# 192 features as 128 + 64 rows, the 64-row rests of two items on the two halves of the array, and a rebuilt opening

## What was changed

Features lie as one chunk of 128 rows and one of 64. The 64-row weights of `q` stand on rows 0 to 63 and those of `k` on rows 64 to 127 of one tile (`wqk`), `v`'s on both halves (the load is issued twice), `w1`'s alternately by item; the transposes write the rest of the features on both halves. Where the partner of an item is next in the list, the two rests are issued first, into two banks, each on its half of the rows, and the 128-row matmuls follow. The bias row goes: its products come out on all 128 rows (`biasb`) and are added on VectorE, whose split of the position terms gets one step more. In the opening, the transposed maxima are written on all 128 rows, so that the item `scale` goes; scaling and rounding is one operation, clipping another that reads the low 16 bits as integers, both on VectorE; ScalarE rounds nothing; text is normalised on VectorE; the norms go tile by tile; the identity is loaded by GpSimd's queue; `posw` and `v`'s weights are moved up in SyncE's queue; `WARM` and the order of the items change.

```diff
-WARM = {("peak",): 9, ("scale",): 3, ("tok", 1): 6, ("vt", 0): 2}
+WARM = {("peak",): 12, ("posg",): 4, ("tok", 1): 4, ("xnT", 0): 2, ("vt", 0): 2, ("xnT", 1): 4, ("vt", 1): 1}
...
-    add("scale", eng="V")
     add("posg", eng="A")
-    for n in range(1, 1 + 2 * B):
+    for n in (1, 2):
         add("tok", n, eng="V")
     add("xnT", 0, eng="A")
     add("vt", 0, eng="A")
+    add("xnT", 1, eng="A")
+    add("vt", 1, eng="A")
+    add("v", 1, 0, eng="A")
+    for n in (3, 4):
+        add("tok", n, eng="V")
+    add("xnT", 2, eng="A")
     add("wa", eng="A")
-    for n in (1, 2):
-        add("xnT", n, eng="A")
-    add("vt", 1, eng="V")
-    add("ta", eng="V")
+    add("v", 2, 0, eng="A")
     for n in (1, 2):
         add("v", n, VH - 1, eng="V")
+    add("ta", eng="V")
     for n in (3, 4):
         add("xnT", n, eng="A")
     add("q", 0, 0, eng="A")
+    add("k", 0, 0, eng="A")
     for n in (3, 4):
         add("v", n, VH - 1, eng="V")
-        add("aT", n - 3, eng="A")
+    for n in (0, 1):
+        add("aT", n, eng="A")
     add("q", 0, 1, eng="A")
+    add("k", 0, 1, eng="V")
     add("aT", 2, eng="V")
-    fill = [("k", 0, 0), ("k", 0, 1), ("v", 1, 0), ("v", 2, 0)]
+    fill = []
     fill += [(kind, 0, p) for p in range(2, PAIRS) for kind in "qk"]
     fill += [(kind, 1, p) for p in range(2) for kind in "qk"]
     for b in range(B):
...
-    rest = [("v", 3, 0), ("v", 4, 0)] + [(kind, 1, p) for p in range(2, PAIRS) for kind in "qk"]
+    rest = [[("v", 3, 0), ("v", 4, 0)]] + [[("q", 1, p), ("k", 1, p)] for p in range(2, PAIRS)]
...
-        if rest and g < G:
-            add(*rest.pop(0))
+        if rest and g % 2 == 0:
+            for it in rest.pop(0):
+                add(*it)
...
+
+
+    kind, key, _ = item
+    if kind == "q":
+        return "k", key
+    if kind == "v" and key[0] % 2 == 1:
+        return "v", (key[0] + 1, key[1])
+    if kind == "f1" and key[1] % 2 == 0:
+        return "f1", (key[0], key[1] + 1)
+    return None
+
+
...
+
+    kind, key, _ = item
+    if kind == "v":
+        return (key[0] - 1) % 2
+    if kind == "f1":
+        return key[1] % 2
+    return int(kind == "k")
+
...
             sp.dma_start(wf, wpat).then_inc(ld["w"], 16)
+            sp.dma_start(posw[:], wpos).then_inc(ld["pos"], 16)
+            sp.dma_start(wv_s[:, 0, 0:HDV], wv).then_inc(ld["wv"], 16)
+            sp.dma_start(wv_s[0:REST, 1, 0:HDV], wv_tail).then_inc(ld["wvt0"], 16)
             sp.dma_start(wqT_s[:], wqT).then_inc(ld["wqT"], 16)
-            sp.dma_start(wv_s[0:KP, :, 0:HDV], wv).then_inc(ld["wv"], 16)
+            sp.dma_start(wv_s[REST:TP, 1, 0:HDV], wv_tail).then_inc(ld["wvt1"], 16)
             sp.dma_start(wq_s[:], wq).then_inc(ld["wq"], 16)
+            sp.dma_start(wqk_s[:], wqk).then_inc(ld["wqk"], 16)
             sp.dma_start(colv[:], cols).then_inc(ld["cols"], 16)
...
         def _(pool):
-            nc.gpsimd.memset(ones[:], 1.0).then_inc(ones_set, 1)
-            nc.gpsimd.memset(neghalf[:], -0.5).then_inc(ones_set, 1)
+            pool.dma_start(idf[:], ident).then_inc(ld["id"], 16)
+            nc.gpsimd.memset(neghalf[:], -0.5).then_inc(neghalf_set, 1)
...
-            pool.wait_ge(ones_set, 2)
-            root(0)
-            pool.wait_ge(rstd_ready, 1)
-            nc.gpsimd.tensor_scalar(xn[:, 0, :], h[:, 0, :], meanvar[:, 0, 0:1], rstd[:, 0:1],
-                                    ALU.subtract, ALU.mult).then_inc(text_normed, 1)
-            nc.gpsimd.memset(qz[:], 0.0).then_inc(zeroed, 1)
-            wait_zeroed(pool, "qz")
-            root(1)
-            root(2)
-            pool.wait_ge(rstd_ready, 3)
+            pool.wait_ge(neghalf_set, 1)
+            for nth in range(4):
+                root(nth)
...
             act.dma_start(xf[:, 1, :], xpat[:, 1, :]).then_inc(ld["x1"], 16)
-            act.dma_start(idf[:], ident).then_inc(ld["id"], 16)
             act.dma_start(h[0:B * NT, 0, :], txt.rearrange("b n d -> (b n) d")).then_inc(ld["txt"], 16)
-            act.dma_start(posw[:], wpos).then_inc(ld["pos"], 16)
             act.dma_start(tokb[:], tok_b.partition_broadcast(TP)).then_inc(ld["tokb"], 16)
...
-
-            act.wait_ge(x_shifted, 1)
-            nc.scalar.activation(w8, wf, ACT.Copy, bias=-ROUND).then_inc(x_rounded, 1)
-            for b in range(B):
-                act.wait_ge(x_shifted, 2 + b)
-                nc.scalar.activation(x8[:, :, b * NP:(b + 1) * NP], xf[:, :, b * NP:(b + 1) * NP], ACT.Copy,
-                                     bias=-ROUND).then_inc(x_rounded, 1)
             for i, (kind, key, eng) in enumerate(items):
...
-                    src = bank[:, 0:KT * H * NB].rearrange("p (k f) -> p k f", k=KT)
-                    nc.scalar.activation(wv_s[0:KP, :, HDV:], src[0:KP], ACT.Copy, scale=DK ** -0.5)
-                    last = nc.scalar.copy(wv_s[BIAS:BIAS + 1, 0, HDV:], src[BIAS:BIAS + 1, 0, :])
+                    src = bank[:, 0:3 * H * NB].rearrange("p (k f) -> p k f", k=3)
+                    nc.scalar.activation(wv_s[:, :, HDV:], src[:, 0:2, :], ACT.Copy, scale=DK ** -0.5)
+                    last = nc.scalar.copy(biasb[:], src[:, 2, :])
                 elif kind == "k":
...
-                nc.vector.tensor_reduce(peaks[:, k:k + 1], xf[:, k, :], AX_X, ALU.max,
-                                        apply_absolute_value=True).then_inc(peak_found, 1)
-            dve.wait_ge(peak_found, KT)
-            nc.vector.tensor_tensor(peaks[:, 2:3], peaks[:, 0:1], peaks[:, 1:2], ALU.max).then_inc(peak_found, 1)
+            nc.vector.tensor_reduce(peaks[:, 0:1], early[0:KP, 0:KT * BP], AX_X, ALU.max,
+                                    apply_absolute_value=True).then_inc(peak_found, 1)
             dve.wait_ge(ld["w"], 16)
-            nc.vector.tensor_reduce(peaks[:, 3:4], early[0:KP, KT * BP:KT * BP + KT * D], AX_X, ALU.max,
+            nc.vector.tensor_reduce(peaks[:, 1:2], early[0:KP, KT * BP:KT * BP + KT * D], AX_X, ALU.max,
                                     apply_absolute_value=True).then_inc(peak_found, 1)
...
-            dve.wait_ge(ld["txt"], 16)
-            wait_zeroed(dve, "h")
...
+            def divide_round(n):
+                part, _, _, of = pieces[n]
+                nc.vector.tensor_scalar(part, part, scales[0:KP, 4 + of:5 + of], ROUND, ALU.mult,
+                                        ALU.add).then_inc(x_rounded, 1)
+
+            def clip(n):
+                _, integers, part8, _ = pieces[n]
+                dve.wait_ge(x_rounded, n + 1)
+                nc.vector.tensor_scalar(part8, integers, QMAX, -QMAX, ALU.min, ALU.max).then_inc(x_clipped, 1)
...
+                    last = nc.vector.tensor_reduce(scales[:, 0:2], bank[:, 0:2 * KP].rearrange("p (s n) -> p s n", s=2),
                                                    AX_X, ALU.max)
-                elif kind == "scale":
-                    last = nc.vector.tensor_copy(scales[:], bank[:, 0:3])
...
-                    src = bank[0:rows, c0:c0 + H * NB].rearrange("p (h f) -> p h f", f=NB)
                     part = a3[0:rows, n]
                     rest = arow[0:rows, n]
-                    nc.vector.tensor_copy(part[:, :, 0:NB], src).then_inc(a_step, 1)
                     if kind == "v":
                         empty_v(nc.vector.tensor_copy, dve, *key, bank)
-                    dve.wait_ge(a_step, 3 * n + 1)
-                    last = nc.vector.tensor_tensor(rest, src, part[:, :, 0:NB], ALU.subtract)
+                    last = nc.vector.tensor_tensor(rest, bank[0:rows, c0:c0 + H * NB].rearrange("p (h f) -> p h f", f=NB),
+                                                   biasb[0:rows].rearrange("p (h f) -> p h f", f=NB), ALU.add)
...
-                    nc.vector.reciprocal(srow[:, 4:6], srow[:, 2:4]).then_inc(scale_found, 1)
-
-                    dve.wait_ge(ln_step, ln[0])
-                    ln_done(nc.vector.bn_aggr(meanvar[:, 0, :], stats[:, 0, :]))
-                    nc.vector.tensor_scalar(vareps[:, 0:1], meanvar[:, 0:1, 1], EPS, None, ALU.add).then_inc(var_ready, 1)
-                elif kind == "scale":
-                    wait_emptied(dve, "scale")
-                    pieces = [(wf, 1)] + [(xf[:, :, b * NP:(b + 1) * NP], 0) for b in range(B)]
-
-                    def divide(src, s):
-                        nc.vector.tensor_scalar(src, src, scales[0:KP, s:s + 1], QMAX, ALU.mult,
-                                                ALU.min).then_inc(x_scaled, 1)
-
-                    def shift(n):
-                        dve.wait_ge(x_scaled, n + 1)
-                        src = pieces[n][0]
-                        nc.vector.tensor_scalar(src, src, -QMAX, ROUND, ALU.max, ALU.add).then_inc(x_shifted, 1)
-
-                    divide(*pieces[0])
-                    divide(*pieces[1])
-                    shift(0)
-                    shift(1)
-                    divide(*pieces[2])
-                    shift(2)
-                elif kind == "tok" and key[0] == 2:
-                    wait_emptied(dve, "tok", 2)
```

(174 more changed lines are left out.)

110 lines of the change are left out of this document (48 added, 62 removed).

## The program it belongs to

```python
s = maximum(max(abs(v)), 1e-8) / 127; fake_quant(v) = round(clip(v / s, -127, 127)) * s
h = concat([fake_quant(patches) @ fake_quant(w).T + b, txt])          # 2 x 288 x 192
n = layernorm(h)
q, k, v = n @ Wq, n @ Wk, n @ Wv              # 8 heads, 64 wide (q, k) and 96 wide (v)
logits = (q/8 + content_bias) @ k.T + relative_shift((q/8 + pos_bias) @ (mask_embed @ Wpos).T)
h = h + softmax(logits) @ v @ Wout + bout
h = h + gelu(layernorm(h) @ W_in.T + b_in) @ W_out                    # 192 -> 768 -> 192, exact gelu
```

## Where the time went without the edit

| what | value |
|---|---|
| time, median of 2 runs | 137.05 us (136.63 to 137.48) |
| profiled execution | 136.79 us, span 135.0 us |
| PE busy | 125.0 us, 93% |
| VectorE, ScalarE, GpSimd busy | 67.7, 65.3, 45.1 us |
| chain that ended last | PE 79%, DMA 5%, ACT 4%, DVE 3%, POOL 3% |
| q and k products (two groups of 32 matmul records) | 9.7 and 9.0 us |
| v products, feed-forward-in products | 12.5 us each |

### Profiler output for the unedited kernel

The page is one execution under the profiler, slowest core; times in us unless marked ns, Lnnn a source line. Parts: engine busy times, 40 slices in busy tenths (PEclk is TensorE's granted clock), DMA queues, the critical chain, the costliest instruction groups (busy, mean ns, idle before and its releaser), DMA issues.

```text
span 135.0 us, 3414 instructions
## 1 busy us (share of the span) xinstructions
PE 125.0 (93%) x1178; PEld 81.4 (60%) x1178; DVE 67.7 (50%) x261; ACT 65.3 (48%) x209; POOL 45.1 (33%) x108
## 2 busy tenths in 40 slices
PE   6759999999999999999899979999969999999992
PEld 2235685556577665665445535677546679887781
DVE  0582779647366756569716743847450232520041
ACT  0414141785368467498944972856268120224400
POOL 6053246000009209678814860917150000300000
PEclk9975799999999999999999999999999999999999
DMA  4999950000677998910000000000000000010001
GB/s 131 295 277 296 333 168 7 0 5 0 180 228 211 230 235 237 224 43 5 0 0 2 5 2 5 0 0 0 5 0 0 5 0 0 0 34 29 0 29 46
DMA packets 8176, 11.03 MB, mean 82 GB/s; under 512 B 1408, under 2 KB 6624, under 8 KB 8160
## 3 DMA queue, kind: packets, MB, share of 16 engines
q1 hardware_dynamic: 7056, 9.62, 26.2%
q10 hardware_dynamic: 592, 0.61, 1.8%
q0 software_dynamic: 512, 0.59, 1.7%
HBM read 5.06 MB, written 0.44 MB: 41 GB/s over the span
## 4 chain that ended last, share of the span: by engine, by line
PE 79%; DMA 5%; ACT 4%; DVE 3%; POOL 3%; issue 2%; ACTq 1%
PE psum L866 13%; PE psum L978 9%; PE psum L880 9%; PE psum L1005 9%; PE psum L989 6%; PE psum L1015 6%; DMA posw<-in_wpos 5%; PE psum L916 4%; PE psum L945 4%; PE psum L929 4%; PE psum L798 2%; ACT att L524 2%; PE psum L971 2%; POOL att L495 2%; PE psum L858 2%; PE psum L904 2%
## 5 line engine op out<-in xcount | busy, mean ns | idle before, releaser
L524 ACT ACTIVATE att<-att,nmax 128x288 f32<-128x288 f32 x36 | 18.9, 525 | 7.2 <-DVE nmax L699 7.1
L699 DVE CUSTOM_DVE_ANT_0 att<-psum,att 128x288 f32<-128x288 f32 x36 | 15.7, 447 | 5.3 <-PE psum L938 3.3
L495 POOL TENSOR_SCALAR att<-att,rsum 128x256 f32<-128x256 f32 (+1 forms) x36 | 17.4, 485 | 0.0
L480 POOL DMA_DIRECT2D att<-tpos x16 | 8.2, 520 | 23.9 <-ACT tpos L386 23.9
L492 POOL TENSOR_SCALAR textw<-att,rsum 128x32 f32<-128x32 f32 x32 | 9.4, 294 | 19.2 <-DVE rsum L639 19.1
L945 PE MATMUL psum<-idf,att 128*128 128x128 f32 x72 | 13.0, 285 | 2.5 <-POOL att L495 1.1
L945 PEld LDWEIGHTS psum<-idf,att 128*128 128x128 f32 x72 | 7.7, 141 | 9.4 <-issue 4.8
L457 POOL TENSOR_TENSOR rstd<-vareps,neghalf 128x2 f32<-128x2 f32 (+2 forms) x5 | 4.1, 820 | 26.1 <-DVE vareps L619 23.2
L1005 PE MATMUL psum<-xnT,w_s 96*128 96x256 f32 (+1 forms) x48 | 12.5, 409 | 0.2 <-ACT xnT L533 0.2
L880 PE MATMUL psum<-wv_s,xnT 96*128 96x384 f32 (+2 forms) x32 | 12.5, 529 | 0.0
L978 PE MATMUL psum<-attT,v 128*32 128x288 f32 x192 | 12.5, 408 | 0.0
(11 more groups left out here) (121 smaller groups left out, 201.7 us busy)
## 6 DMA issues: line engine op xcount, KB each, us to landing
att<-tpos SPq DMA_DIRECT2D x32, 144.0 KB, 4.6
w_s<-in_w SPq DMA_DIRECT2D x2, 576.0 KB, 12.1
wv_s<-in_wv SPq DMA_DIRECT2D x1, 576.0 KB, 7.7
wo_s<-in_wout SPq DMA_DIRECT2D x1, 576.0 KB, 10.2
att<-tpos POOLq DMA_DIRECT2D x16, 36.0 KB, 3.6
attT<-in_bucket_mask SPq DMA_DIRECT2D x1, 447.5 KB, 9.5
wqT_s<-in_wqT SPq DMA_DIRECT2D x1, 386.0 KB, 4.7
wq_s<-in_wq SPq DMA_DIRECT2D x1, 384.0 KB, 8.5
```

Source lines behind the costliest of these rows:

```text
L495: nc.gpsimd.tensor_scalar(e, e, rsum[:, g:g + 1], 1.0, ALU.mult, ALU.mult).then_inc(weights_done, 1)
L524: nc.scalar.activation(e, e, ACT.Exp, bias=nmax[:, g:g + 1], scale=-1.0, accum_out=esum[:, g:g + 1]).then_inc(exp_done, 1)
L699: last = nc.vector.tensor_tensor_reduce(e, bank[:, 0:N], e, -1.0, BIG, ALU.add, ALU.min, nmax[:, g:g + 1])
```

## On the chip

The edit cost 5.8% of the run time.

The changed kernel takes 145.57 us at the median of 11 runs (143.46 to 147.21), the kernel before 136.91 us (135.75 to 137.95, 10 runs). The ratio is 1.0576, with a 95% interval of 1.0514 to 1.0637: slower by 5.8%. The ratio is of the runs within 1.5% of the fastest of each kernel, with medians of 144.5 and 136.63 us, so the loss that it stands for is 7.9 us. The forecast was 128.7 us.

A forecast was written before the change was run, and what follows sets the result against it. From 15 us on, outside attention, PE's own time was taken as the bound. 137.0 - 8.8 (overlapping rests) + 1.2 (transposes) - 3.0 (opening) + 1.5 (bands) + 0.8 (extra bank, gaps) = 128.7 us, range 125.5 to 132.3.

The forecast's parts named there:

- From 15 us on PE's own time sets the end.: Outside attention from 15 us on: PE hardly stops, so its own time sets the end where the change acts.
- with less filler between the bursts: Bands' transfers, 45 to 55 us, DMA engines fully loaded: PE will wait for free slots, adding 1.5 us.
- The overlap of two rests: Products over 192 features: paired 64-row rests overlap as the scores do, saving 8.8 us over q/k, v and f1 pairs.
- The added transposes: Second norm: each transpose becomes three instructions, one an fp32 matmul of two records, charged 1.2 us.
- The opening: Before 15 us: earlier posw, fewer scale steps and more early fillers start the patch product near 10 us, 3 us net saved.
- The identity on GpSimd's queue: Opening, part of the way to about 140 us: holds up scales, keeps clock low; slower by over 2% given 0.02.

## Review

### Why the prediction was wrong

**The main cause of the loss, which the prediction did not name.** The change reorders the work ahead of the position bands: the first halves of v for two tiles and one q/k pair, which stood between the bursts of band products, now come before the first of them. The bands leave by 32 transfers of 144 KB, which cannot start before these products, and from then on the transfers set the length of the stage: from the first band product to the first scores it takes 16.7 us, hardly less than the 17.3 before. So PE does more before the stage and has too little to do in it. It stands idle for 4.4 us, held up by band slots that come free only when a transfer has landed, and then does scores and v products at half clock for 6 us. Putting those products back between the bursts brought 145.57 us down to 139.78 (ratio to the kernel before 1.0576 to 1.0182). That is about 5.4 us of the loss of 7.9; about 0.9 us of it can be that the two first halves of v, which then stand next to each other, share the array (2.42 us instead of 3.36). Putting the same products in front in the old kernel, and nothing else, made it slower by 2.6% (1.0257, with an interval from 1.0102 to 1.0413): its stage became 2.0 us shorter (15.3) for 4.5 us of products moved out.

**"From 15 us on PE's own time sets the end."** This was the first step that failed. It was read from a busy share near 100% from 45 to 55 us, and the same row showed the DMA engines at 1.00. It was true of the old order, in which PE had no gap from 45 to 55 us, but with little to spare: in the old kernel with 4.5 us of PE's work moved out of the stage, the stage lost 2.0 us and then waited for transfers. The prediction charged 1.5 us for bands "with less filler between the bursts". It counted the filler that is gone but not that the same filler had moved in front, where it delays the start of the transfers: the first band product started at 39.10 us in the changed kernel and at 35.55 with the products put back. For the same reason what the pairs save inside this stage shortened it by 0.2 us only (17.1 us with the products put back, 17.3 before).

**Half clock after the opening was put at nothing.** In the changed kernel the granted clock stays at 1.00 through the idle time of 50 to 55 us and falls to 0.50 as the first scores start, until 62 us: 3.4 us lost against the same products in the kernel with the moved products put back between the bursts (6.79 us instead of 3.43).

**The overlap of two rests** (the 64-row halves of two items issued together, forecast to save 8.8 us) was right in mechanism and too large in size. The four rest records of a pair take 0.69 us, 0.17 each, so they do overlap. But the forecast took 0.15 and left the 128-row records at the old 0.27; they take 0.29 (four in 1.17 us). A q/k pair saves 0.28 us, not 0.49. A v pair, from its start to that of the next item, takes 2.42 us instead of 2.77 and saves 0.35, not 0.65. A feed-forward pair saves 0.24 us at 256 columns (1.69 against 1.92 to 1.97) and 0.14 at 320 (2.01 against 2.15), not 0.5. Eight, three and twice three of them give 2.2 + 1.1 + 1.1 = 4.4 us of PE's time, where 8.8 were forecast. The two first halves of v that the new order left without a partner cost 0.6 us more than before (3.36 instead of 2.78). The price of changing form, which the forecast put at nothing, shows in a run where each rest goes directly ahead of its own 128-row product: every two records take 0.68 us, against 0.54 for two 96-row records in a row, so about 0.14 us a change, an estimate from these three figures. The Trainium skill says, in "TensorEngine Tiling (Array Packing)", under "Key Properties", that changing the tiling mode drains the engine, while tiles of one mode load and multiply in parallel; both runs agree, with 0.68 us per two alternating records and 0.69 us per four rests on the two halves.

**The added transposes** of the second norm were charged 1.2 us and cost about 1.75: for the last three tiles they take 1.95 us instead of 0.9, so 1.05 us, and about 0.7 more for two tiles in the attention stage. With the pairs' savings behind the first scores (about 2 us) they come out even: from the first scores to the end the kernel with the moved products put back takes 85.25 us, the old one 85.33.

**The opening** was forecast 3 us shorter and is about 3 us longer. With 6 us it is the largest single term between the forecast and the measured time, before the pairs (4.4 us) and the bands' stage (about 5 us where 1.5 were charged). Its first half came as said: the patch product started at 9.4 us instead of 13.6. What followed gave it back: 32 records of position products (2.9 us) instead of 16 (1.5), more fillers, three transposes a tile, the norms one tile at a time, and the norm of the third image tile queued on VectorE behind the emptying of a v product (0.56 us) and the five steps that split its position terms (1.2 us). With the moved products put back, the transposes of that tile start at 25.73 us, where they started at 22.80 before. That gap of 2.9 us is what remains of the loss in that kernel (137.9 us of span against 135.0). Which of these parts weighs most was not separated and stays open. In that kernel the v products of this stretch ran at half clock. Ten fillers that held the clock at 1.00 through it did not shorten it (140.64 us), since they put those products off by 1.8 us and PE then waited 0.93 us for that norm; so the half clock there is not the whole of it.

**The identity on GpSimd's queue,** named as part of the way to a slower kernel, plays no part: with it back on ScalarE's queue the changed kernel took 145.24 us (ratio 1.0617, where the changed kernel has 1.0576 and the intervals overlap). The product that needs the identity started at 6.39 us instead of 6.46. The Trainium skill says, in "DMA: Bandwidth & Descriptors", under "Issuing engines are not separate DMA queues", that transfers run on the same 16 engines whichever engine issued them; the traces are in line with it, with 4.1 us from issue to landing for the identity on ScalarE's queue and 4.4 us on GpSimd's.

### What to carry to other kernels

Where a stage feeds transfers that fill the DMA engines, the start of the first transfer is what to protect. Here 4.5 us of products moved ahead of it put the end of the stage off by about 2.5 us, and in the changed kernel the idle time was followed by 3.4 us lost to half clock. Left between the bursts, 4.3 us of products lengthened the stage by 0.4 us only (17.1 us against 16.7). Read the DMA share of a window beside PE's busy share before taking PE's records as the price: at 1.00 in both, work taken out of the stage need not shorten it. And count a saving on paired half-array products with the change to and from the full array in it: issue the rests of two items together on the two halves, never one rest directly ahead of its own full product, and look which items a new order leaves without a partner.
